# Resizing the state-space chunks and moving the angle rounding and the second image turn in a fused token, attention and expert kernel

### Which function is being tuned?

```python
def token(x):                       # x: (16, 256, 64, 2), the C coefficients; becomes an image of 256 x 256
    dtA = (-exp(inv_A_real) + 1j * A_imag) * exp(log_dt)[:, None]
    dA = (1 + dtA / 2) / (1 - dtA / 2)
    V = exp(log(dA)[:, :, None] * arange(256))
    return 2 * einsum('chn,hnl->chl', C * B, V).real

def attention(x):                   # 16 heads of 16, with a positional encoding of sines and cosines
    x = x + pos_encoding
    out = softmax(q @ k.T / scale * factor) @ v
    return layernorm(x + out @ Wo.T + bo) * gamma + beta

def experts(x):                     # 2 shared and 16 routed experts, 4 chosen for each token
    gate = top4(softmax(x @ router_w.T))
    return sum(gelu(x @ up_e) * gate_e @ down_e)

h = concatenate([token(x), txt], axis=1)         # 256 + 128 tokens of 256
h = h + attention(layernorm(h))
h = h + experts(layernorm(h))
```

### What does the change do?

The chunks of VectorE are of 32, 24 and 24 columns instead of 32, 32 and 16, those of GpSimd of 24, 12 and 12 instead of 24 and 24, and TensorE takes them by turns. The rounding of the angles moves from VectorE to the end of GpSimd's chunks. The reduction of the angles comes behind the statistics of the text. The second image is turned ahead of the waits of the first encoding instead of behind it. The sequence of filler products of TensorE is the same.

```diff
-DVE_CHUNKS = ((0, 32), (32, 32), (64, 16))
-POOL_CHUNKS = ((80, 24), (104, 24))
+DVE_CHUNKS = ((0, 32), (32, 24), (56, 24))
+POOL_CHUNKS = ((80, 24), (104, 12), (116, 12))
 PE_CHUNKS = (
     (0, "POOL", POOL_CHUNKS[0]),
     (0, "DVE", DVE_CHUNKS[0]),
+    (1, "POOL", POOL_CHUNKS[1]),
     (1, "DVE", DVE_CHUNKS[1]),
-    (1, "POOL", POOL_CHUNKS[1]),
+    (2, "POOL", POOL_CHUNKS[2]),
     (2, "DVE", DVE_CHUNKS[2]),
 )
...
-                    def whole_turns():
-                        dve.wait_ge(angle, 1)
-                        dve.tensor_scalar(whole[:, :, :, :], turns[:, :, :, :], MAGIC, None, ALU.add) \
-                            .then_inc(angle, 1)
...
-                    whole_turns()
-                    part_turns()
-
                     dve.wait_ge(text_in, 16)
...
                     for b in range(BATCH):
                         dve.bn_aggr(first_mv[:, b, HALVES, :], first_stats[:, b, HALVES, :])
+                    part_turns()
                     dve.wait_ge(k_full, len(DVE_CHUNKS) + len(POOL_CHUNKS))
                     turn_image(dve, 0)
...
                         at_pool.append(done[0])
+                    pool.wait_ge(angle, 1)
+                    pool.tensor_scalar(whole[:, :, :, :], turns[:, :, :, :], MAGIC, None, ALU.add).then_inc(angle, 1)
...
                 def encode(b):
 
+                    if b == 0:
+                        turn_image(dve, 1).then_inc(image_turned, 1)
                     dve.wait_ge(centred, b + 1)
                     dve.wait_ge(rstd_done[0], b + 1)
...
                     ins.then_inc(x_ready, 1)
-                    if b == 0:
-                        turn_image(dve, 1).then_inc(image_turned, 1)
```

### What did one profiled run look like?

How to read it: one execution, slowest core, us unless ns; L and a number is a source line. 1 busy time by engine, 2 the same in 40 slices (tenths; PEclk the granted TensorE clock), 3 DMA queues, 4 the chain that set the end, 5 groups by cost and what they waited for, 6 DMA issues and landing times.

```text
span 240.8 us, 4631 instructions; the slowest of 8 cores (240.0 to 241.0 us)
## 1 busy us (share of the span) xinstructions
PE 180.0 (75%) x1693; PEld 137.2 (57%) x1693; DVE 164.4 (68%) x426; ACT 133.9 (56%) x205; POOL 111.9 (46%) x134
## 2 busy tenths in 40 slices
PE   0000000556999988898999989899999999999994
PEld 0000000555695743333434534599989999999994
DVE  1999999996989899999985673539864423222221
ACT  5333989005279555766679587552457554454440
POOL 6000699932998607456620110053642545544441
PEclk9999999999999999999999999999999999999999
DMA  1999500000063090000000000060362062552301
GB/s 39 312 337 344 203 0 0 3 5 4 1 255 141 35 354 7 5 2 3 5 2 3 2 1 3 4 179 21 67 127 70 4 148 74 117 112 79 65 0 65
DMA packets 8053, 19.26 MB, mean 80 GB/s; under 512 B 1152, under 2 KB 4960, under 8 KB 7648
## 3 DMA queue, kind: packets, MB, share of 16 engines
q1 hardware_dynamic: 7520, 18.42, 25.7%
q10 hardware_dynamic: 512, 0.56, 0.6%
HBM read 13.32 MB, written 0.84 MB: 59 GB/s over the span
## 4 chain that ended last, share of the span: by engine, by line
PE 51%; DVE 13%; ACT 4%; issue 3%; POOL 2%; DMA 1%; SPq 1%; DVEq 0%; ACTq 0%; POOLq 0%
PE ring L1252 9%; PE ring L1185 7%; PE ring L1187 6%; PE ring L1186 6%; PE av_ps L1269 5%; ACT probs L887 3%; DVE m_neg L1057 3%; PE side L1185 3%; PE side L1186 3%; PE side L1187 3%; PE av_ps L1186 2%; PE av_ps L1187 2%; PE av_ps L1185 2%; DVE h L1017 1%; DVE xa L1007 1%
## 5 line engine op out<-in xcount | busy, mean ns | idle before, releaser
L1132 POOL TENSOR_TENSOR act_l<-gated,act_h 128x384 fp32r<-128x384 f32 x36 | 36.9, 1028 | 51.0 <-ACT act_h L840 51.0
L1057 DVE TENSOR_REDUCE m_neg<-ring 128x2 f32<-128x768 f32 x48 | 44.2, 952 | 3.5 <-PE ring L1252 2.5
L887 ACT ACTIVATE probs<-ring 128x768 f32<-128x768 f32 x48 | 37.9, 809 | 14.7 <-PE ring L1252 10.8
L668 PE MATMUL kps<-GR,ZR 128*32 128x32 f32 x256 | 7.4, 242 | 47.5 <-POOL GI L637 42.1
L941 DVE TENSOR_TENSOR gated<-gated,gates 128x384 f32<-128x384 f32 x30 | 17.9, 601 | 34.3 <-ACT gated L829 34.0
L1252 PE MATMUL ring<-QK 64*128 64x384 f32 x192 | 33.9, 408 | 4.2 <-ACT probs L887 2.2
L668 PEld LDWEIGHTS kps<-GR,ZR 128*32 128x32 f32 x256 | 6.9, 155 | 47.7 <-issue 42.1
L1252 PEld LDWEIGHTS ring<-QK 64*128 64x128 f32 x192 | 16.3, 183 | 28.4 <-issue 12.1
L1185 PE MATMUL ring<-dn_h,act_h 128*128 128x256 f32 x108 | 30.6, 283 | 0.1
L1186 PE MATMUL ring<-dn_l,act_h 128*128 128x256 f32 x108 | 30.4, 281 | 0.0
L1187 PE MATMUL ring<-dn_h,act_l 128*128 128x256 f32 x108 | 30.4, 281 | 0.0
(11 more groups left out here) (250 smaller groups left out, 451.8 us busy)
## 6 DMA issues: line engine op xcount, KB each, us to landing
gates<-gate_dram SPq DMA_DIRECT2D x15, 384.0 KB, 4.6
up_raw<-in_w_up SPq DMA_DIRECT2D x1, 2304.0 KB, 16.3
dn_raw<-in_w_down SPq DMA_DIRECT2D x1, 2304.0 KB, 22.6
QK<-qk_h SPq DMA_DIRECT2D x8, 192.0 KB, 2.5
QK<-qk_h SPq DMA_DIRECT2D x4, 384.0 KB, 2.7
QK<-qk_l SPq DMA_DIRECT2D x8, 192.0 KB, 2.5
ws_raw<-in_w_small SPq DMA_DIRECT2D x1, 1040.0 KB, 10.1
row_b<-in_rows ACTq DMA_DIRECT2D x1, 512.0 KB, 7.8
```

Of the source, the lines that this page charges most:

```text
L887: read(act.activation(probs[:, r % NP], psum(what, n, b).rearrange("p (e n) -> p e n", e=2)[:, :, 0:TOK], ACT.Exp), what, n, b, 2)
L1057: read(dve.tensor_reduce(m_neg[b][:, n // NT // PART, n % NT, :, n // NT % PART], psum(what, n, b).rearrange("p (e n) -> p e n", e=2)[:, : ...
L1132: pool.tensor_tensor(act_l[:, u % 3, :], gated[:, u % 3, :], act_h[:, u % 3, :].bitcast(f32), ALU.subtract).then_inc(lo_done, 1)
```

### What were the times without the change?

| | us |
|---|---|
| median of 3 runs | 251.39 |
| lowest and highest | 243.6, 251.51 |
| profiled execution, its own time | 242.99 |
| profiled execution, span of the slowest core | 240.8 |

### What was expected?

It took TensorE's state-space products, ending the first stage, as the bound: 1.4 us gained there less 0.1 for the second turn, about 1.3 us or 0.5%, giving 250.1 us from a median of 251.39; range 241.8 to 251.4.

### What happened to the run time?

Run time went down by 0.54%.

| | before | after |
|---|---|---|
| median of 6 runs, us | 251.4 | 242.41 |
| lowest | 243.35 | 241.87 |
| profiled execution, own time | 242.99 | 242.47 |
| profiled execution, span of the slowest core | 240.8 | 240.1 |

The medians can't be set against each other, since four of the six runs of before and two of the six of after were slowed by 3% or more on some cores, so the comparison rests on the others: a ratio of 0.9946, 95% interval 0.993 to 0.9963. That is 0.5% faster, forecast as 250.1/251.39 = 0.9949. The forecast was set on the median of 251.39 us, so only the difference of 1.3 us can be judged, not the 250.1 us.

The account below looks back on a forecast made before the run.

Parts of the forecast that it names:

- an idle of 1.71 us: TensorE's last stretch of state-space products, 50.5 to 56.4 us: a pause the profile ascribes to issue and to no other engine.
- The arrival times: First stage: VectorE's last chunk still comes near 52.6 us, GpSimd's last ends near 51.9 instead of 49.9 us.
- About 1 us of the pause stays: TensorE's last stretch: the pause is no wait for data, and about 1 us of its 1.71 us was expected to stay.
- 24 columns left rather than 72, so unbroken the products end at 53.9 us: TensorE from 50.5 us: 24 columns remain rather than 72; at about 53 ns per column, products would end at 53.9 us.
- the end was forecast at 13.3: End of TensorE's products with about 1 us of pause: near 55.0 us in the profile, 1.4 us earlier than 56.4.
- The rounding should be in by 53.5 us: GpSimd after its chunks: rounding of 768 elements in by 53.5 us, sine by 55.6; VectorE is spared 0.55 us while waiting.
- The second turn costs 0.1 us and brings nothing, hidden by the filler products: Second image turn, about 0.6 us, in a 0.59 us gap awaiting the root: costs 0.1 us; previously hidden by four fillers.
- The largest chance: Whole kernel: within 2% was given 0.91, faster by over 2% 0.06, slower by over 2% 0.03.
- The way to slower: First stage: pause stays whole or grows, GpSimd's rounding comes late, the moved turn is paid in full; then 252 us.

### Why was the prediction right, and where its steps were off?

**The main cause.** The gain comes from the chunk sizes and their order alone. With nothing but these changed the kernel took 0.9945 of the time before (0.9925 to 0.9966), with the whole change 0.9946, and with the chunks put back and the rest of the change kept 1.0001 (0.9982 to 1.002). TensorE's chunk products, which the program's first stage waits for, end 1.21 us earlier (medians of eight cores: 14.24 us after the first product before, 13.03 after). Sizes and order were tried apart only for GpSimd's second chunk, told below.

**What bounded it: instructions, not data.** The prediction named an idle of 1.71 us ahead of the last products that was no wait for data, and left its cause open. Most of the gain is that idle: 1.42 us at the median before, 0.28 after, so 1.14 of the 1.21 us. (Part of a pause lies under the 0.3 us of the record ahead of it. An estimate without this, from the products' end with 48 records left out, 12.22 + 0.64 us, and from the start of VectorE's last chunk with its 96 records, 10.95 + 1.28 + 0.3 us, gives the pause 0.9 us of the gain and the shorter rest 0.3.) The runs show that the idle hangs on a place in TensorE's program. Each matmul of the chunks gives two records in the timeline, 512 in all. The idle stood behind record 476 on all eight cores; with 84 records of empty products put ahead it stood behind record 392 of the 512, again on all eight, and with 48 records left out, so that the products ended ahead of that place, it was gone and they ended 2.02 us earlier for 0.64 us less work. It ended 2.9 to 3.7 us after the engine had passed the record 128 earlier, in the kernels before and after, in that with the empty products ahead and in the kernel after with GpSimd's second chunk left whole, whereas 128 records without a wait take only 1.7 us (13.3 ns each). The Trainium skill says in "Advanced Engine Details and Errata", ISA Cache, that an engine's instructions come in lines of 16 KB or 256 instructions and that there are two lines; the trace agrees, with 13 packets of 0.016 MB on queue 8 for TensorE's 3386 product and load records, and places 128 products with their 128 loads apart. "Runtime: NRT & Kernel Launch", Instruction fetch mechanics, another page of the Trainium skill, calls the cost of crossing into a new block "mostly hidden"; in this stretch it was not, with 1.14 to 1.71 us of idle per core. No row names the packet as what ends the pause, but the times tie them: in the kernels before and after a packet comes 0.6 to 1.5 us after each such place is passed, the pause ends 2.3 to 2.7 us after the last of them, and with the empty products ahead both moved together.

**Why the new order shortens the pause.** Before, 288 records ran from 50.5 us in one stretch and record 348 was passed 124 records into it, about 10.45 us after the first product. After, VectorE's smaller second chunk starts the stretch 0.8 us earlier, and the 12 columns of GpSimd that TensorE has done in its idle time before it leave only 76 records to that place. It is passed near 9.0 us, and the next block of instructions comes about 0.5 us after the last chunk needs it, instead of 1.4 to 2.0 us. With GpSimd's second chunk left whole and the rest of the change kept, the products ended at 13.63 us, so half of their 1.21 us was gone, and the kernel took 0.998 of the time before (0.9958 to 1.0001).

**Steps that missed.** The arrival times came as said: VectorE's last chunk at 10.88 us after the first product in both kernels, GpSimd's at 10.14 (forecast 51.9 us, which is 10.2). "About 1 us of the pause stays": 0.28 us stayed, except on one core with 1.08. "24 columns left rather than 72, so unbroken the products end at 53.9 us": this was to bring 0.8 us (56.4 less 1.71 is 54.7), and without the idle the ends are 12.82 and 12.75 us, 0.07 apart. The rest of the stretch was 0.5 us longer than summed (12.75 instead of 12.2 us after the first product), because the sum took the start of the last record for its end, and one record lasts 0.3 us, and because another 0.3 us of the pause lies under the record ahead of it. The two errors nearly cancelled: the end was forecast at 13.3 and came at 13.03 us. That is in part luck, as the pause was left unexplained.

"The rounding should be in by 53.5 us": it took 2.14 us on GpSimd, against 0.55 on VectorE, and came at 12.3 us after the first product, 0.5 later than said. The rows of after and of before:

```profile
52.68 2.14 POOL L649 TENSOR_SCALAR X<-X 128x768 f32<-128x768 f32 x1
...
52.51 0.55 DVE L433 TENSOR_SCALAR X<-X 128x768 f32<-128x768 f32 x1
```

VectorE waited 0.43 us for it, and the sine, ready at 14.17 us instead of 13.28 with the chunks alone, became the last in the first stage: the second began 0.26 us later than with the chunks alone.

"The second turn costs 0.1 us and brings nothing, hidden by the filler products": it cost 0.02 us (from the second stage's start to the end of the encoding 3.96 us before, 3.98 after), and from there to the first q product went 0.13 us less than before at the median. In the profiled core that product waited 0.45 us for VectorE behind the fillers, so they did not hide VectorE wholly. The clock differs from core to core in this stretch, so that 0.13 us is not shown to be the turn's.

**The sum.** Forecast were 1.3 us: 1.4 gained by the products, less 0.1 for the second turn. The second stage begins 0.84 us earlier and the end comes 1.07 us earlier in the traces; the ratio of the times, 0.9946, is 1.3 us of 243.4, and its interval reaches from 0.9 to 1.7 us. So the size came out although the pause, the rest of the stretch and the rounding were each off. The largest chance was given to a change within 2%. The way to slower named three things: the rounding did come late, but the pause shrank and the turn cost next to nothing.

### What carries over to other kernels?

When TensorE runs many short products and the profile shows an idle "issue" with no releaser, count the records up to it. Here it stood at the same count after a change of data and order and moved with what stood ahead of it, and that pointed to the supply of instructions. What helped was to pass the place one block earlier sooner, by feeding small pieces into idle time ahead of the last stretch, or to need fewer instructions. Work put into an idle gap can cost, since it puts off the next place and has a pace of its own. An operation moved to an engine that ends late should be priced there first: what was free on the waiting engine (0.55 us) became the last link on the other (2.14 us).

### What was not expected of the hardware?

Work that looks free was not: in the kernel with the chunks alone changed, 84 records of empty products in an idle gap of TensorE, 1.1 us at the 13.3 ns of the real ones, took 3.2 to 3.7 us and put the end of the products back by 0.73 us (13.04 to 13.77), though no result of theirs was used. Most of it was their own pace, 53 ns apart at first and 32 ns later; 84 of them put ahead of everything took 4.31 to 4.69 us, 51 to 56 ns each. All of them write the same place with the same operands; whether that is the reason was not tried.

With 48 of the 512 records left out of the kernel before (a part of the sum is then missing), two of the eight cores lost the gain again in the second stage. These are stretches of core 0 and core 1 in that kernel, with the time TensorE was busy and, behind the five engines, the granted clock:

```profile
62.00:65.00 3.00, 2.22 (x7) 2.25 (x8) 2.92 (x10) 0.00 (x0) 2.92 (x4) 0.50 0.00 0
65.00:68.00 3.00, 3.00 (x11) 3.00 (x10) 1.21 (x3) 1.16 (x2) 2.94 (x5) 0.50 0.18 66
```

```profile
62.00:65.00 3.00, 2.25 (x13) 2.28 (x14) 2.92 (x10) 0.59 (x1) 2.92 (x4) 1.00 0.00 0
65.00:68.00 3.00, 3.00 (x22) 3.00 (x21) 2.96 (x9) 1.92 (x4) 2.94 (x5) 1.00 0.54 204
```

Core 0 (above) stands at 0.50, the level of 1.2 GHz, and shows 18 products in 6 us; core 1 (below) at 1.00, 2.4 GHz, shows 35. Cores 0 and 7 reached their second transposes about 2 us after the others (29.9 us after the first product, median 27.8), and their spans were 241.5 and 241.4 us against 239.0 to 239.6. The single times of that kernel lie near 241.9 or near 243.7 us, so the same seems to happen from run to run. Ahead of it TensorE had waited 1.89 us for VectorE's encoding on core 0 and 0.51 us on core 1. So in this kernel two cores lost to the clock what the earlier start had given; whether the length of that wait or the fillers decide it was not tried.
